# Pair attentions: one transpose for the maxima, and totals turned by VectorE in 32x32 blocks

**Trace summary.** One profiled execution on the slowest core, in us unless ns is written; L12 is line 12 of the kernel. 1 busy time (PEld: TensorE's weight loads), 2 busy tenths in 40 slices (PEclk: granted clock), 3 DMA queues, 4 the chain that ended last, 5 costly groups with the idle time before them and its releaser, 6 DMA issues. The chain is left out here.

```text
span 2722.6 us, 48683 instructions
## 1 busy us (share of the span) xinstructions
PE 2496.9 (92%) x20217; PEld 1321.3 (49%) x20217; DVE 1702.5 (63%) x2156; ACT 1159.5 (43%) x1526; POOL 1238.3 (45%) x809
## 2 busy tenths in 40 slices
PE   4999999999999999999994799997869999999969
PEld 2344444344444454555552566665535555555535
DVE  2577767877765766666657476764435566666644
ACT  2444444445444435444442244444124444444432
POOL 2577777766775535555550000000005455555520
PEclk9999999999999999999995799998879999999979
DMA  4000000000000000000000000000000000000000
GB/s 106 1 1 1 0 1 1 1 1 1 1 1 10 1 1 1 1 1 1 1 1 11 21 3 3 3 3 2 0 1 1 1 1 1 1 1 1 1 0 16
DMA packets 19183, 14.08 MB, mean 5 GB/s; under 512 B 3090, under 2 KB 17811, under 8 KB 18836
## 3 DMA queue, kind: packets, MB, share of 16 engines
q1 hardware_dynamic: 18964, 10.97, 1.6%
HBM read 9.39 MB, written 1.57 MB: 4 GB/s over the span
## 5 line engine op out<-in xcount | busy, mean ns | idle before, releaser
L1371 POOL TENSOR_TENSOR sums<-sums,p 128x1024 f32<-128x1024 f32 (+3 forms) x384 | 815.3, 2123 | 386.0 <-PE ps L1029 344.1
L1210 DVE TENSOR_REDUCE half_max<-ps 128x2 f32<-128x1024 f32 (+3 forms) x384 | 439.6, 1145 | 330.3 <-PE ps L1010 317.9
L1114 ACT ACTIVATE p<-ps 128x1024 f32<-128x1024 f32 (+3 forms) x384 | 347.5, 917 | 212.2 <-PE ps L989 153.0
L986 PE MATMUL ps<-q,k 64*128 64x512 f32 (+3 forms) x1792 | 425.2, 553 | 0.0
L781 POOL TENSOR_TENSOR sums<-sums,p 128x1024 f32<-128x1024 f32 (+3 forms) x160 | 277.1, 1732 | 198.5 <-PE ps L549 182.1
L1029 PE MATMUL ps<-p,v 128*64 128x512 f32 (+3 forms) x1536 | 338.7, 555 | 0.0
L989 PE MATMUL ps<-max_row,pick 64*128 64x512 f32 (+3 forms) x896 | 325.6, 723 | 0.0
L1230 DVE RECIPROCAL inverse<-total 128x128 f32<-128x128 f32 x256 | 239.9, 940 | 15.9 <-ACT total L1150 12.3
L1010 PE MATMUL ps<-k_near,q_near 64*128 64x512 f32 (+2 forms) x896 | 199.8, 442 | 40.0 <-DVE half_max L1210 39.9
L697 DVE TENSOR_REDUCE half_max<-ps 128x2 f32<-128x1024 f32 (+3 forms) x128 | 129.3, 1010 | 123.1 <-PE ps L530 109.3
L1590 ACT ACTIVATE p<-ps 128x2048 f32<-128x2048 f32 (+1 forms) x80 | 136.6, 1708 | 161.7 <-PE ps L1493 90.7
(11 more groups left out here) (252 smaller groups left out, 3990.9 us busy)
## 6 DMA issues: line engine op xcount, KB each, us to landing
q_w<-in_wq SPq DMA_DIRECT2D x3, 512.0 KB
o_w<-in_wo SPq DMA_DIRECT2D x3, 512.0 KB
k_w<-in_wk SPq DMA_DIRECT2D x2, 512.0 KB
v_w<-in_wv SPq DMA_DIRECT2D x2, 512.0 KB
out<-x SPq DMA_DIRECT2D x4, 256.0 KB, 2.9
scratch<-in_wq_t SPq DMA_DIRECT2D x1, 512.0 KB, 5.4
scratch<-in_w_out SPq DMA_DIRECT2D x1, 512.0 KB, 7.7
gate<-in_gate SPq DMA_DIRECT2D x1, 320.0 KB
```

Source lines behind the costliest of these rows:

```text
L986: nc.tensor.matmul(out[:, head, 0:width], a.k[rows, owner(i) % 3, k * P:(k + 1) * P], a.q[rows, i % 3, s * BANK + lo:(s + 1) * BANK], star ...
L1114: act.activation(probabilities(g)[:, :, lo:BANK], score[g % 2][:, :, 0:BANK - lo], ACT.Exp)\
L1210: last = v.tensor_reduce(out, chunk_ps[:, :, 0:hi - lo], AX.X, ALU.max, negate=True)
L1371: pool.tensor_tensor(sums, sums, probabilities(g)[:, :, lo:BANK], ALU.add).then_inc(summed, 1)
```

**Starting point.**

- time, median of 3: 2740.98 us (2740.84 to 2741.83)
- profiled execution: 2724.3 us, span 2722.6 us
- TensorE busy / weight loads: 2496.9 us (92%) / 1321.3 us
- VectorE, ScalarE, GpSimd busy: 1702.5, 1159.5, 1238.3 us
- reciprocals of totals (L1230, L717): 256 of 940 ns and 128 of 940 ns
- TensorE's waits for row maxima (L1010, L530): 39.9 us in 49 and 9.1 us in 20 waits
- additions of outputs to x on VectorE (L1251): 68 of 683 ns
- copies of totals / of maxima on ScalarE (L1150 / L1146): 64 of 597 ns / 64 of 594 ns

**Reference program.**

```python
q, k, v = einsum(x, w_q), einsum(x, w_k), einsum(x, w_v)   # 16 heads of 64
scores = einsum('bhsq,bhtq->bhst', q, k) / 8               # the first: no mask; the others: causal
weights = softmax(scores, axis=-1)                         # exp(score - row max) / row total
x = x + einsum('bsf,df->bsd', concat(weights @ v), w_o)
```

**Modification.** The maxima of the four tiles of a half are put in columns t and 64 + t of one 128x128 tile, so that one transpose turns them; ScalarE then copies that out four times, once for each tile, with a mask that keeps the tile's two rows, and the matmul that spreads them adds four rows. The totals are no longer copied by ScalarE: VectorE transposes the bank in 32x32 blocks, takes the reciprocal of one column of each block (16 columns), and transposes them, broadcast, back. The product with the inverses comes two steps earlier than before. `stream_phase` gets the same edits as `attention_phase`:

```diff
-                    for t in range(TPG):
-                        last = nc.tensor.transpose(small[:, t * P:(t + 1) * P], a.neg_max[:, part, t, :], m.ident[:])
+                    last = nc.tensor.transpose(small[:, 0:P], a.neg_max[:, part, 0, :], m.ident[:])
...
-                    last = act.activation(a.max_row[:, part, :], small, ACT.Copy)
-                else:
-                    if unit(i, part) >= 1:
-                        act.wait_ge(inverted, QUARTERS * unit(i, part))
-                    last = act.activation(a.total[:], small, ACT.Copy)
+                    for t in range(TPG):
+                        last = act.activation(a.max_row[:, part, t * P:(t + 1) * P], small[:, 0:P], ACT.Copy,
+                                              scale=a.row_mask[:, t:t + 1])
...
-                        v.tensor_tensor(a.neg_max[:, s, :, 0:P:HD], a.half_max[:, 0], a.half_max[:, 1], ALU.min)\
+                        v.tensor_reduce(a.neg_max[:, s, 0, :].rearrange("p (h t) -> p t h", h=2)[:, 0:TPG, :],
+                                        a.half_max[:].rearrange("p a t h -> p t h a"), AX.X, ALU.min)\
                             .then_inc(max_ready, 1)
...
-                v.reciprocal(a.inverse[:, cols], a.total[:, cols]).then_inc(inverted, 1)
+            def turn_total(n, i, s):
+
+                dve.wait_ge(small_mm, n + 1)
+                if unit(i, s) >= 1:
+                    dve.wait_ge(inverted, unit(i, s))
+                v.transpose(a.turned[:], small).then_inc(small_out, 1)
+
+            def invert(i, s):
+                u = unit(i, s)
+                dve.wait_ge(small_out, use_of["total", i, s] + 1)
+                if u >= 1:
+                    dve.wait_ge(spread, u)
+                v.reciprocal(a.inverses[:], a.turned[:].rearrange("p (b q) -> p b q", q=QB)[:, :, 0])\
+                    .then_inc(inverted, 1)
+
+            def spread_inverse(i, s):
+                u = unit(i, s)
+                dve.wait_ge(inverted, u + 1)
+                if u >= 1:
+                    dve.wait_ge(normed, u)
+                v.transpose(a.inverse[:].rearrange("p (b q) -> p b q", q=QB),
+                            a.inverses[:].unsqueeze(2).to_broadcast([P, BANK // QB, QB])).then_inc(spread, 1)
...
                     at = i * NS + when["total", s] + 1
-                    for quarter in range(QUARTERS):
-                        inverts_at[at + quarter] = (i, s, quarter)
-                    norms_at[at + QUARTERS] = (i, s)
+                    inverts_at[at + 1] = (i, s)
+                    norms_at[at + 2] = (i, s)
...
                 if g in inverts_at:
                     invert(*inverts_at[g])
+                    spread_inverse(*inverts_at[g])
                 for n, kind, i, part in uses_at.get(g - 1, ()):
-                    if kind == "out":
+                    if kind == "total":
+                        turn_total(n, i, part)
+                    elif kind == "out":
                         add_out(n, i, part)
```

More of the change, by code:

```diff
@@ L142, in _ @@
                 pool.wait_ge(consts, 2 + 3 * n)
-                pool.affine_select(out=rows_of_ones[half], in_=rows_of_ones[half], compare_op=ALU.not_equal,
-                                   fill=1.0, base=0, pattern=[[0, P]], channel_multiplier=1).then_inc(consts, 1)
+                pool.affine_select(out=rows_of_ones[half], in_=rows_of_ones[half], compare_op=ALU.is_ge,
+                                   fill=1.0, base=-TPG, pattern=[[0, P]], channel_multiplier=1).then_inc(consts, 1)
                 pool.affine_select(out=a.shifted_ident[half], in_=a.shifted_ident[half], compare_op=ALU.not_equal,
@@ L399, in attention_phase @@
         weighed, mixed_out = sem("weighed"), sem("mixed_out")
-        inverted, normed = sem("inverted"), sem("normed")
+        inverted = sem("inverted")
+        spread, normed = sem("spread"), sem("normed")
         w = weights_of(a, tag)
@@ L457, in attention_phase @@
         BEGIN = FIRST - FIRST % 2
+        BY_VECTOR = ("total", "out")
         rounds = [(kind, i, part) for _, kind, i, part in uses if kind in "qk"]
@@ L669, in _ @@
                 for n, kind, i, part in uses_at.get(g, ()):
-                    if kind != "out":
+                    if kind not in BY_VECTOR:
                         take_small(n, kind, i, part)
@@ L693, in row_max @@
                 else:
-                    out = a.neg_max[:, s, t % TPG, 0:P:HD]
+                    out = a.neg_max[:, s, 0, t % TPG:P:HD]
                     if t % TPG == 0 and i >= 1:
@@ L708, in row_max @@
                         v.sem_inc(max_ready, 1)
[L710 to L716, removed]
-                v.reciprocal(a.inverse[:, cols], a.total[:, cols]).then_inc(inverted, 1)
+            def turn_total(n, i, s):
[17 more added lines that the diff above has]
+                            a.inverses[:].unsqueeze(2).to_broadcast([P, BANK // QB, QB])).then_inc(spread, 1)
             def normalise(i, s):
                 u = unit(i, s)
-                dve.wait_ge(inverted, QUARTERS * (u + 1))
+                dve.wait_ge(spread, u + 1)
                 dve.wait_ge(mixed_out, u + 1)
@@ L794, in shape_constants @@
     blank, shaped = sem("blank"), sem("shaped")
-    for buffer, value in ((a.later[:], 0.0), (a.tri_scores[:], 0.0), (a.tri_chunk[:], 0.0), (a.unit32[:], 0.0), (a.pick4_raw, 0.0)):
+    for buffer, value in ((a.row_mask[:], 0.0), (a.later[:], 0.0), (a.tri_scores[:], 0.0), (a.tri_chunk[:], 0.0), (a.unit32[:], 0.0), (a.pick4_raw, 0.0)):
         pool.memset(buffer, value).then_inc(blank, 1)
-    pool.wait_ge(blank, 5)
+    pool.wait_ge(blank, 6)
     for rows in (slice(0, HD), slice(HD, P)):
+        pool.affine_select(out=a.row_mask[rows], in_=a.row_mask[rows], compare_op=ALU.not_equal, fill=1.0, base=0,
+                           pattern=[[-1, TPG]], channel_multiplier=1).then_inc(shaped, 1)
         pool.affine_select(out=a.later[rows], in_=a.later[rows], compare_op=ALU.is_ge, fill=MASKED, base=0,
                            pattern=[[-HD, 2], [1, P]], channel_multiplier=-1).then_inc(shaped, 1)
-    pool.wait_ge(shaped, 2)
+    pool.wait_ge(shaped, 4)
     for rows in QUADRANTS:
@@ L810, in shape_constants @@
                            pattern=[[0, P]], channel_multiplier=1).then_inc(shaped, 1)
-    pool.wait_ge(shaped, 18)
+    pool.wait_ge(shaped, 20)
     pool.tensor_copy(a.pick4[:], a.pick4_raw).then_inc(shaped, 1)
@@ L935, in stream_phase @@
         BEGIN = FIRST - FIRST % 2
-        BY_VECTOR = ("out", "line")
+        BY_VECTOR = ("total", "out", "line")
         rounds = [(kind, i, part) for _, kind, i, part in uses if kind in "qk"]
@@ L1937, in build @@
         a.later = sb("later", [P, 2, P], BF16)
+        a.row_mask = sb("row_mask", [P, TPG])
         a.half_max = sb("half_max", [P, 2, TPG, 2])
@@ L1940, in build @@
         a.mixed_raw = sb("mixed_raw", [P, 2, BANK])
-        a.mixed, a.total, a.inverse = sb("mixed", [P, BANK]), sb("total", [P, BANK]), sb("inverse", [P, BANK])
+        a.mixed, a.inverse = sb("mixed", [P, BANK]), sb("inverse", [P, BANK])
+        a.turned, a.inverses = sb("turned", [P, BANK]), sb("inverses", [P, BANK // QB])
         a.pick = sb("pick", [P, P], F32R)
```

**Forecast.** The prediction took TensorE's queue to bound the three attentions on pairs of heads: 2741 - 41 (transposes) - 15 (waits for the maxima) + 62 (stall) = 2747 us, range 2712 to 2775.

**Effect.** Change in run time: -0.31%.

The changed kernel takes 2731.98 us (median of 9 runs, 2729.42 to 2733.47); the kernel before, run beside it, 2740.84 us (2726.41 to 2742.81). The ratio is 0.9969, 95% interval 0.9959 to 0.9980: 9 us faster, where slower was forecast. The trace of before shown above is of one of its shorter executions (2724.3 us, TensorE's mean granted clock 0.957); a second trace of the same kernel took 2737.24 us at 0.945, and since its undisturbed items are as long (45.63 us without a mask, 35.69 causal), items are compared between traces and times between medians.

The account below looks back on a forecast made before the run.

Parts of the forecast that it names:

- slower was forecast: Whole kernel: 2747 us predicted against 2741; chances slower 0.50, same 0.15, faster 0.35.
- The stall: Causal attentions: TensorE waits about 2 us for the small bank behind the early product, in 31 halves, 62 us.
- the forecast's own sum: Whole kernel: 2741 - 41 (transposes) - 15 (waits for the maxima) + 62 (stall) = 2747 us.
- priced the product at 2 us: VectorE's early product in causal halves: 2.25 us with GpSimd adding, entered as 2.0 us in the stall's chain.
- the "short" price of 0.93 us: VectorE's early product without GpSimd adding: 0.93 us, making the stall some 30 us instead of 62.
- The transposes: TensorE's queue: three of four transposes per half removed, about 0.43 us each half, 41 us over 96 halves.
- The waits for the maxima: TensorE's waits of about 49 us for VectorE: about 2 us freed per half saves perhaps 15 us.
- ScalarE: Four masked copies instead of one, less its copy of the totals: about even, and not the limit.

**Why the prediction was wrong: the stall came, but smaller than it was priced.**

**The main cause.** The change is two halves of nearly the same size and opposite sign. The single transpose with what belongs to it, put alone into the kernel before, made it 39 us faster (2700.92 us); turning the totals on VectorE with the product two steps earlier, put in alone, made it 36 us slower (2776.56 us). Together they come to 9 us faster. (An item is a pair of heads in one of the two batches; an undisturbed one lies away from the stretches in which VectorE also quantises.) The second half loses in the main because the product with the inverses now falls on the step in which TensorE makes the previous output. It must wait until that matmul has read the buffer `mixed`, and only after the product and a row maximum does VectorE add the output to x and free the one small PSUM bank. TensorE stood 1.12 us for it in a causal item, and the item took 36.35 us instead of 35.68, in spite of what the transposes saved. With the product alone put back at its old step the causal item of the stream took 35.15 us, and the kernel 2716.88: in the last attention TensorE now waited 1.58 us in an item for the next half's totals, which stood behind the late product in VectorE's queue. With the bank taken out ahead of that product as well, the kernel took 2685.19 us.

**The stall** was forecast in its place and by its chain, and mis-sized: 2 us in each of 31 items, 62 us in all. Between the item with the early product and with the late one lie 1.2 us (36.35 - 35.15 in the stream; in the last attention 36.39 - 35.20, where the late product also had the bank taken out ahead of it), and 31 x 1.2 = 37 us. This is the step that failed: with 37 in place of 62 the forecast's own sum would have been 2722 us, faster than before. It priced the product at 2 us, because GpSimd would be adding; it took 1.12 us, and the stall with it 1.12 instead of 2. The long time is not a price of the product: it waits for the add that GpSimd has begun, and ends 0.55 us behind it. For a product that took 2.25 us before the change, the add ended at 1213.41 and the product at 1213.96; in the new place they ended at 1219.34 and 1219.89, but there most of the add was over when the product came. Nor was the "short" price of 0.93 us a product by itself. In the kernel before an add was under way beside it, too, and ended 0.55 us ahead of it:

```profile
1224.26 0.72 POOL L1371 TENSOR_TENSOR sums<-sums,p 128x256 f32<-128x256 f32 x1
```

After the change a product that meets no add takes 0.68 us:

```profile
1204.22 0.68 DVE L1269 TENSOR_TENSOR mixed<-mixed_raw,inverse 128x512 f32<-128x512 f32 x1
```

**The transposes** were forecast at 0.43 us for a half and 41 us in all. From the one transpose to the next matmul it is 0.26 us, where four had 0.58: 0.32 us, 96 x 0.32 = 31 us. Dividing the time of four by four was wrong, since the first of the row takes 0.26 us and each that follows only about 0.11.

**The waits for the maxima**, "perhaps 15 us", were ascribed to the freed VectorE. The relief in the undisturbed items came from an instruction that the prediction didn't look at: the smaller of the two half maxima, 128 x 8 numbers, was an operation with two inputs that took 1004 ns on average, and became a reduction with one, 172 ns. That alone, put into the kernel before, ended TensorE's wait of 0.52 us in an item without a mask, took the item from 45.63 to 44.84 us and the time to 2728.61 us. In the whole change TensorE waited again, 0.40 us in each item without a mask, behind a product of 2.52 us that stood ahead of a row maximum; with the product at its old step this wait was gone, and the item took 44.24 us instead of 44.59. So the early product also cost 0.35 us in each of these items, a loss for which the forecast had no term. VectorE's own busy time, 229 us less, is not clearly worth anything. With the product late and the bank taken out first the time was 16 us less than with the single transpose alone, and in the two traces the stream took 1297.6 and 1308.3 us; but with the product late and the bank as it was, which is the same code in the stream, it took 1306.0. How much of the 16 us is VectorE's is open.

**ScalarE** was forecast to be about even and off the path, and this step held. Its four copies took 1.14 us together, where one of 0.59 and a copy of the totals of 0.60 had stood; its busy time went from 1159.5 to 1153.0 us. With the four copies and the totals still its own, the single transpose alone gained 39 us.

**What stays open.** With the sizes as measured the sum is 2741 - 31 - 9 + 37 = 2738 us: about even, so that the forecast came within 15 us of 2731.98 partly because its errors cancel. Counted by undisturbed items the whole change would be a loss of some 4 us (16 items of -1.04 and 31 of +0.67), and the traces agree: the stream of the first two pair attentions and the last one, each from its first transpose of maxima to its last, took together 1883.1 and 1889.1 us in the two traces of before and 1891.3 after. The medians say 9 us less. Of the two traces nearest the medians (2737.24 before, 2731.98 after) the later one is shorter between the stream's last such transpose and the last attention's first: 636.4 us before, 628.8 after. Almost all of that stretch is code that the change leaves alone, and the first trace of before has 626.2 there; TensorE's mean granted clock in it was 0.85, 0.86 and 0.87 in the order of these three. The executions of the kernel before scatter by more than 9 us as well (2726 to 2743 us). So it is not shown that the 9 us, and with them the sign, come from the work that was changed. Shown are the two halves and the stall.

**What to carry to other kernels.**

When work is moved earlier, look in the schedule for what its new step holds: here a product landed on the step of a matmul that still read the buffer it writes, and behind it in the same queue stood the only instruction that could free TensorE's bank. On an engine that takes its work in order, put what frees another engine's buffer ahead of what only feeds a later step; that and the old step of the product turned 2732 into 2685 us. And price such a change by halves: each alone moved the time by 36 us and more, the sum by 9.

**What was not expected of the hardware.**

In these traces an operation of VectorE with two inputs in SBUF waits for the add that GpSimd has under way, however small it is. The minimum over 8 numbers a partition took about 1.64 us in the undisturbed items without a mask, where GpSimd adds without a break, and ended 0.03 us behind the add that it met. In the undisturbed causal items, where GpSimd was idle at that moment, it took 0.17 us; the reduction with one input always took 0.17.

```profile
158.98 1.64 DVE L1217 TENSOR_TENSOR neg_max<-half_max 128x8 f32<-128x8 f32 x1
```

```profile
1211.05 2.36 POOL L1371 TENSOR_TENSOR sums<-sums,p 128x1024 f32<-128x1024 f32 x1
```

The second row is GpSimd's add behind which the product of 1211.71 ended, 0.55 us after it. The Trainium skill, "SBUF — State Buffer", section "Who interferes with whom", says that a VectorE instruction with two SBUF inputs contends with a GpSimd instruction that reads SBUF, while one with at most one SBUF input, outside the two-port performance modes, does not, and that issue order decides who blocks. By that rule the minimum waits and the reduction doesn't; the traces agree, with 1.64 against 0.17 us.

The transposes in 32x32 blocks cost about as much as a plain pass over 512 columns: 0.72 us out of PSUM and 0.71 us from the broadcast 16 columns, where the addition of 512 columns to x took 0.68. With the reciprocal of 16 columns (0.25 us) that is 1.7 us for what four reciprocals did in 3.8.
